# Bank order of a group's four tiles in a pairwise bilinear tower: copied tile first, the other three multiplied in one instruction

### What does this kernel compute?

```python
e = jnp.stack([tbl_0[ids[:, 0]], tbl_1[ids[:, 1]], ...], axis=1)      # (512, 40, 32)
iidx, jidx = jnp.triu_indices(40, k=1)
z = jnp.einsum('bpd,pde,bpe->bp', e[:, iidx, :], bilinear_matrices, e[:, jidx, :])   # (512, 780)
h = jnp.concatenate([z, dense_ctx], axis=1)                            # (512, 796)
h = jnp.maximum(h @ W_top1 + b_top1, 0.0)                              # 512
h = jnp.maximum(h @ W_top2 + b_top2, 0.0)                              # 256
y = h @ W_top3                                                         # (512, 1)
```

### What was edited?

The order of a group's banks goes from tiles 0, 3, 1, 2 to 3, 0, 1, 2. Tiles 0, 1 and 2 become one VectorE instruction where their three banks do not wrap round the circle of seven and their embeddings lie evenly. GpSimd takes over the copied tile from group 37 instead of 34, and its eight merges are moved to later steps of the plan. What each block waits for follows from the order of the banks by the same functions as before.

```diff
-POOL_FROM = 34
+POOL_FROM = 37
...
 PLAN = """
...
-    cross 8 1, cross 8 2, merge 1 0, ahead 3 3 3, cross 8 3, merge 1 1, cross 8 4, merge 1 2, ahead 4 0 4
-    cross 8 5, merge 1 3, cross 8 6, merge 2 0, ahead 4 1 4, turn 9, cross 8 7, merge 2 1, view 4 0, cross 9 0
-    merge 2 2, ahead 4 2 4, view 4 1, cross 9 1, merge 2 3, view 4 2, cross 9 2, ahead 4 3 4, view 4 3, cross 9 3
-    view 4 4, cross 9 4, ahead 5 0 5, view 4 5, cross 9 5, inner 4 0, ahead 5 1 5, inner 4 1, ahead 5 2 5
+    cross 8 1, cross 8 2, ahead 3 3 3, cross 8 3, cross 8 4, ahead 4 0 4, cross 8 5, merge 1 0, cross 8 6
+    merge 1 1, ahead 4 1 4, turn 9, cross 8 7, merge 1 2, view 4 0, cross 9 0, merge 1 3, ahead 4 2 4, view 4 1
+    cross 9 1, merge 2 0, view 4 2, cross 9 2, merge 2 1, ahead 4 3 4, view 4 3, cross 9 3, merge 2 2, view 4 4
+    cross 9 4, merge 2 3, ahead 5 0 5, view 4 5, cross 9 5, inner 4 0, ahead 5 1 5, inner 4 1, ahead 5 2 5
...
 def lying():
...
-            for t in (0, COPIED, *range(1, COPIED)):
+            for t in (COPIED, *range(COPIED)):
                 yield groups, t
...
 def products(m):
...
-        if runs[-1] != [0] and beside and even:
+        if beside and even:
             runs[-1] = run
```

### What does the profiler show before the change?

One profiled execution on the slowest core, in us unless ns is written; L12 is line 12 of the kernel. 1 busy time (PEld: TensorE's weight loads), 2 busy tenths in 40 slices (PEclk: granted clock), 3 DMA queues, 4 the chain that ended last, 5 costly groups with the idle time before them and its releaser, 6 DMA issues.

```text
span 301.5 us, 3665 instructions
## 1 busy us (share of the span) xinstructions
PE 187.7 (62%) x1480; PEld 53.5 (18%) x1481; DVE 150.6 (50%) x202; ACT 84.8 (28%) x129; POOL 124.6 (41%) x126
## 2 busy tenths in 40 slices
PE   8942401110022001214998999999999999999996
PEld 3300000000000000001451222222222222222234
DVE  2621100000000000004789999999999988988830
ACT  5400002400000000000953846634356342452121
POOL 5777777777777777500000000000000049974300
PEclk9975555555555555555899999999999999999999
DMA  6950012991100000000000000000000000000000
GB/s 184 394 198 13 13 14 37 359 398 24 13 13 13 13 13 13 11 0 2 0 3 2 0 2 1 0 2 0 2 0 2 0 2 0 2 1 2 0 2 0
DMA packets 8376, 13.21 MB, mean 44 GB/s; under 512 B 2572, under 2 KB 6032, under 8 KB 7976
## 3 DMA queue, kind: packets, MB, share of 16 engines
q1 hardware_dynamic: 5136, 11.29, 10.4%
q0 software_dynamic: 3072, 1.58, 3.2%
q10 hardware_dynamic: 152, 0.11, 0.1%
HBM read 12.97 MB, written 0.00 MB: 43 GB/s over the span
## 4 chain that ended last, share of the span: by engine, by line
PE 50%; another core or an unknown queue 38%; DVE 9%; ACT 1%; issue 1%; DVEq 0%
PE y_ps L731 16%; PE z_ps L743 14%; PE y_ps L689 8%; PE y_ps L764 6%; DVE prod L617 5%; DVE onehot L597 3%; PE y_ps L787 1%; DVE prod L621 1%; PE y_ps L823 1%; PE y_ps L819 1%; PE z_ps L669 1%; PE z_ps L689 1%; ACT scratch L491 1%; DVE emb_t L603 0%
## 5 line engine op out<-in xcount | busy, mean ns | idle before, releaser
L689 PE MATMUL y_ps<-onehot,scratch 128*32 128x512 bf16 x374 | 43.2, 486 | 106.4 <-DVE onehot L597 60.0
L462 POOL DMA_INDIRECT gathered<-in_table,rows_sb x96 | 93.3, 972 | 29.2 <-issue 28.9
L617 DVE TENSOR_TENSOR prod<-y_ps,emb_t 128x1024 f32<-128x1024 f32 (+1 forms) x107 | 91.2, 896 | 8.9 <-PE y_ps L731 8.9
L597 DVE TENSOR_SCALAR onehot<-scratch,row_of_sb 128x2048 bf16<-128x2048 int16 (+1 forms) x36 | 25.4, 746 | 125.2 <-remote 115.8
L469 POOL TENSOR_TENSOR prod<-y_copy,emb_t 128x512 f32<-128x512 f32 x16 | 20.5, 1279 | 129.0 <-ACT y_copy L531 129.0
L731 PE MATMUL y_ps<-emb_t,m_sb 32*128 32x512 f32 x400 | 57.0, 639 | 2.7 <-DVE prod L617 1.8
L743 PE MATMUL z_ps<-prod,sel_z_sb 128*32 128x512 f32 x400 | 53.1, 604 | 0.0
L531 ACT COPY y_copy<-y_ps 128x512 f32<-128x512 f32 x50 | 29.3, 586 | 47.0 <-PE y_ps L731 46.8
L689 PEld LDWEIGHTS y_ps<-onehot,scratch 128*32 128x32 bf16 x374 | 14.0, 112 | 133.5 <-issue 65.3
L507 ACT CAST emb_t<-y_ps 128x512 bf16<-128x512 f32 x3 | 2.3, 753 | 123.2 <-PE y_ps L689 87.7
L764 PE MATMUL y_ps<-z_sb,w_sb 128*32 128x512 f32 x192 | 25.0, 592 | 0.0
(11 more groups left out here) (43 smaller groups left out, 62.6 us busy)
## 6 DMA issues: line engine op xcount, KB each, us to landing
prod<-in_ids_rows SPq DMA_DIRECT2D x3, 1024.0 KB
m_sb<-in_m_in SPq DMA_DIRECT2D x6, 512.0 KB
w_sb<-in_w SPq DMA_DIRECT2D x1, 1792.0 KB
gathered<-in_table,rows_sb POOLq DMA_INDIRECT x96
scratch<-in_small SPq DMA_DIRECT2D x2, 640.0 KB
scratch<-in_small SPq DMA_DIRECT2D x2, 512.0 KB, 3.7
w_sb<-in_w SPq DMA_DIRECT2D x1, 512.0 KB
m_sb<-in_m_in SPq DMA_DIRECT2D x1, 128.0 KB
```

The lines of the kernel that those rows point to most:

```text
L462: pool.indirect_dma_start(out=gathered[:, g, u, :], out_offset=None, in_=table[:, :], in_offset=bass.IndirectOffsetOnAxis(ap=rows_sb[:, GA ...
L597: nc.vector.tensor_scalar(onehot[:, n % ONEHOT_SLOTS, j:CH, :], looked_ids[:, CH * i + j:CH * i + CH, :], row_of_sb[:, k:k + 1], None, ALU ...
L617: nc.vector.tensor_tensor(prod[:, m % PROD_SLOTS, t:t + n, :], y_ps[:, bank(m, t):bank(m, t) + n, :], emb, ALU.mult).then_inc(prod_ready, 1)
L689: mm = nc.tensor.matmul(look_ps[i][h][DIM * j:DIM * j + DIM, :], part[:, s, j, k, :], onehot[:, n % ONEHOT_SLOTS, j, :], start=(k == 0 and ...
```

### How long did it take before?

| | before |
|---|---|
| median of 3 runs | 302.88 us |
| profiled execution, its own time | 303.31 us |
| span in the profile | 301.5 us |
| TensorE, granted clock from 165 to 285 us | 1.00 |
| TensorE busy, 165 to 240 us (five stretches of 15 us) | 14.76, 14.81, 14.82, 14.71, 14.62 us |
| TensorE busy, 240 to 285 us (three stretches of 15 us) | 15.00, 14.86, 14.84 us |
| VectorE busy, 165 to 240 us | 14.65, 14.58, 14.54, 14.55, 14.52 us |
| VectorE busy, 240 to 285 us | 12.97, 13.33, 12.99 us |
| GpSimd busy, 240 to 285 us | 9.79, 12.69, 7.70 us |
| ScalarE busy, 165 to 240 us | 9.27, 9.32, 5.85, 7.12, 7.70 us |

### Did it help?

The edit cost 1.2% of the run time.

The changed kernel takes 306.96 us as the median of 10 runs (304.04 to 308.39), against 302.74 us (302.04 to 303.63) for 10 runs of the kernel before. The ratio is 1.0118, with a 95% interval of 1.0081 to 1.0155: the change makes the kernel slower, by 2.5 to 4.7 us. Ratios are of mean times, and those in the experiments leave out four of seven runs of the kernel before as slow ones (301.6 to 302.6 us).

The account below looks back on a forecast made before the run. The prediction took TensorE to bound the kernel from 165 us. Some 4 us lost in stalls behind ahead blocks and 1 us regained made 3 net, for 305.5 us, between 302.0 and 307.8.

Parts of the forecast that it names:

- TensorE bounds the stage, and relief of VectorE is off its path: From 165 us: TensorE idles only 1.28 of the 75 us to 240 us; a lighter VectorE gives back little more.
- The triple takes 1.75 us, estimated from 0.68 and 0.53 more per tile: VectorE's product on tiles 0, 1 and 2: about 1.75 us instead of 0.68 and 1.21, saving some 0.1 us a group.
- A stall behind an ahead block, in about 17 of 24 places: TensorE's products behind an ahead block wait for the whole 1.75 us product; banks wrap for 2 of 7 starts.
- 0.15 to 0.35 us each, some 4 us in all: TensorE behind ahead blocks: arrives after 1.86 us, bank ready after 2.0 to 2.2, stall 0.15 to 0.35, some 4 lost.
- VectorE's usual lateness of 0.1 to 0.3 us: VectorE begins its product about 0.1 us late, or 0.3 where two groups follow closely.
- not 0.15: From the end of VectorE's product until TensorE starts: about 0.15 us, 0.25 issue less what 0.59 hides of 0.68.
- 1 us regained: TensorE's idle slices: 1 us regained against some 4 us lost.
- Without an ahead block the wait for ScalarE's copy is looser than the wait for the first product: Groups without an ahead block before them need the predecessor's ScalarE copy instead of its first product; looser, no size given.
- GpSimd's later start is off the path: Groups 34 to 36: VectorE gets a copied tile of about 0.6 us back, off TensorE's path.

### Why was the prediction right, and what it mis-sized?

**The main cause.** The kernel got slower because TensorE had to wait for a bank. Behind each ahead block (a block of the first dense layer done early, which takes a bank of its own) the next group's products take the bank of the previous group's tile 0. Tile 0 had become part of a triple, one VectorE instruction of 1.75 us on tiles 0, 1 and 2, in place of one of 0.68 us. TensorE came to that bank 1.9 us after the previous group's products were there, and in 16 of 24 places VectorE's instruction on it was still running. These stalls add up to 5.60 us. Where only tiles 0 and 1 were together (four places, 1.21 us) VectorE was done 0.29 us before TensorE came. With the triples taken away only in front of ahead blocks, 17 others left, the stage from the first to the last product block took 124.24 us; with 16 left only in front of ahead blocks it took 128.73 us; the kernel before and the changed one have 124.17 and 127.96.

**TensorE bounds the stage, and relief of VectorE is off its path: right.** TensorE's own work in the stage is 120.86 to 120.92 us in all six kernels profiled. A VectorE with fewer instructions brought none of it back.

**The triple takes 1.75 us, estimated from 0.68 and 0.53 more per tile: right.** It took 1753 ns. The Trainium skill, page "VectorE: DVE Perf Modes", section "The TRN2 errata — SBUF-src ops pay a fixed extra latency per instruction", gives (N + 151)/0.96 ns for an fp32 tensor_tensor add of N elements. An estimate by that page for this multiplication of 1536 elements is 1757 ns, and the trace's 1753 agrees.

**A stall behind an ahead block, in about 17 of 24 places: right.** There were 16. The other 8 are groups where tile 0 is finished in an earlier instruction, and none of them stalled: in seven the banks wrap, as forecast, and in one the embeddings don't lie evenly, which the forecast left out. The wait is for the whole instruction, although tile 0 is its first third: in one place products began at 180.24 us where the triple ended at 180.18. That agrees with the Trainium skill, page "Perfetto Trace Analysis", section "Per-engine timelines", by which an instruction of VectorE signals its end once all its bytes are written.

**0.15 to 0.35 us each, some 4 us in all: too small.** Six late stalls, five of them where GpSimd had taken over the copied tile and VectorE had time, were 0.10 to 0.30 us. Seven earlier ones were 0.19 to 0.36. These 13 are of the forecast size. But three were 0.57, 1.00 and 1.07 us and made 2.64 of the 5.60: twice VectorE had had a transpose of 0.70 us to do shortly before the triple, and once it still carried its backlog from the start of the stage. The chain of waits of the changed kernel shows the one of 0.57 us, with the transpose (L603) in it:

```profile
202.82 0.62 DVE emb_t L603
203.44 1.71 DVE prod L617 x2
205.15 0.60 DVE prod L621
205.74 1.68 DVE prod L617
207.42 0.04 issue
207.47 1.14 PE y_ps L731 x8
```

VectorE never waits in it, and TensorE begins at the end of the last product. The forecast reckoned with VectorE's usual lateness of 0.1 to 0.3 us alone, and that is the term that was mis-sized: in front of the three long stalls VectorE began its triple 0.6 to 1.1 us after TensorE had gone on to the sum. In the usual stall two smaller errors partly offset each other. From the end of VectorE's product to TensorE's start it was 0.06 us, not 0.15, and VectorE began its triple 0.14 or 0.34 us after that moment, not 0.1 or 0.3.

**1 us regained: it was 1.76 us, but not for the reason given.** The forecast took it from a lighter VectorE. With the triples in front of ahead blocks taken out, the stalls without an ahead block were 3.33 us, no less than the 3.26 of the kernel before, although 17 triples were left to make VectorE lighter; 2.16 of them were waits for ScalarE's copy (0.76, 0.76 and 0.64 us). The changed kernel has only 1.50 us of them; as I read it, because TensorE's long stalls let the other engines catch up. No run tests this.

**Without an ahead block the wait for ScalarE's copy is looser than the wait for the first product: wrong as a rule.** In the kernel before the copy ended ahead of that product in 40 of 50 groups, mostly by 0.1 to 0.4 us. But with the new order of banks and no triple at all, three groups began 0.57, 0.76 and 0.64 us late behind this copy, TensorE's waits for it came to 2.1 us, and the stage took 124.36 us; the kernel before had 1.8 us of waits for VectorE's products and a stage of 124.17. (One wait of 0.9 us at the start of the stage is in both sums.) In the changed kernel's timeline ScalarE does two pieces of a mixed embedding tile first, and the copy comes too late:

```profile
192.03 1.25 ACT L521 COPY emb_t<-emb_t 32x512 f32<-32x512 f32 x2
193.31 0.59 ACT L531 COPY y_copy<-y_ps 128x512 f32<-128x512 f32 x1
194.00 1.14 PE L731 MATMUL y_ps<-emb_t,m_sb 32*128 32x512 f32 x8 [0.28 <-issue]
```

The copy ends at 193.90 and TensorE starts at 194.00. One wait was exchanged for another of about the same size.

**GpSimd's later start is off the path: right.** With it alone the stage took 124.26 us, against 124.17 in the kernel before.

**The sum.** Forecast were 4 lost, 1 regained, 3 net, which on 302.88 us makes 305.9; the forecast said 305.5, within 302.0 to 307.8. In the stage 5.60 were lost and 1.76 regained, 3.8 net; between the medians lie 4.2 us, and 306.96 is in the range. That the net came so close is in part luck: both terms were too small, by 1.6 and 0.8 us, and the regained one had the wrong reason.

### What carries over to other kernels?

Merging instructions of an engine that is off the path delays the release of the first buffer to the end of the last. Before merging, look up for each buffer when its next writer arrives: here TensorE arrived 1.9 us after its products were there; an instruction of 1.75 us held the bank too long, and one of 1.21 us did not. Where the merge saves the engine something it has no use for, keep the piece that is needed first in an instruction of its own, at least in front of the place that needs it.

Equal stalls that recur on an engine that should be full are the sign to look for: the Trainium skill, page "Perfetto Trace Analysis", section "Optimization Strategy", says that consistent bubbles can mean that there isn't enough SBUF or PSUM for the next tile, and here they recur behind the ahead blocks, the places where the circle of seven banks is one bank tighter.

### What did the runs show of the hardware that was not expected?

The stage ahead of the 50 groups has no fixed length. VectorE's one-hot instructions of 0.75 us stood apart by up to 33 us while GpSimd issued its gathers, and the moments at which they came differed between the profiles. The chain of waits in the changed kernel:

```profile
56.72 0.75 DVE onehot L597
57.47 32.82 another core or an unknown queue
90.31 0.82 DVE onehot L597
91.14 32.78 issue
123.92 0.75 DVE onehot L597
```

and in the kernel with GpSimd's later start alone:

```profile
52.81 0.75 DVE onehot L597
53.57 8.41 another core or an unknown queue
62.00 0.97 DVE onehot L597
62.97 24.94 another core or an unknown queue
87.93 0.75 DVE onehot L597
88.68 32.82 another core or an unknown queue
```

In the first the product blocks begin at 157.7 us, in the second at 148.8. In all six kernels the one-hots follow each other closely only from about 139 us, 10 to 14 us after the last gather was issued, and the more of the 36 are left by then, the later the stage begins: with 11, 16, 18, 18, 23 and 24 left it began at 148.8, 152.4, 153.1, 153.1, 157.7 and 157.7 us. What holds VectorE until then wasn't tried. TensorE's time in the stage without the stalls was the same in all six profiles to a tenth of a microsecond, so a difference of 4 us could be settled there, while single times of one kernel lay up to 7 us apart.
